# Local attention of a transformer on one NeuronCore: inverse roots of the q and k norms by a floor and a power on GpSimd

## The chip, the cores and the metric

One core of a Trainium2 chip. The metric is the device time of one execution in microseconds, from the profile of the device; the kernel is launched once, all inputs are in device memory. Three executions of the kernel before took 2864.89, 2855.14 and 2861.39 us, median 2861.39.

## What is computed

The whole program is a chain of eight blocks on x of 128 sequences of 64 tokens and 128 features: attentions and feed-forward blocks of several kinds. The last block has two layers, each a local attention followed by a gated feed-forward block. Only the local attention is touched. Cut to what matters:

```python
def _layer(x, wqkv, qs, ksc, wo, ...):          # HEADS = 8, DIM_HEAD = 64, WINDOW = 64, INNER = 512
    h = shift_token(x)                           # half of the features come from the token before
    q, k, v = jnp.split(h @ wqkv, 3, axis=-1)    # each split into 8 heads of 64
    q = l2norm(q) * qs                           # l2norm(t) = t / clip(norm(t), 1e-12)
    k = l2norm(k) * ksc
    q, k = rotary_xpos(q, k)
    o = local_attention(q, k, v)                 # causal softmax within the window of 64, times v
    x = x + o @ wo
```

A sequence is as long as a window, so a tile of 128 rows holds two whole sequences. For every row there are 16 norms (8 heads of q and 8 of k). The kernel needs the inverse square root of each sum of squares.

## The kernel before

The program runs as stages: the small attentions, the decoder layer, then for each of two layers `window_attention` (L1665) and `gated_ffn`. Within a stage each engine has its own hand-written queue of instructions, and engines wait for each other by semaphores: `wait_ge` on a count that the producer's `then_inc` raises. `hold` is such a wait followed by a tick of the engine's own counter. An engine works strictly in the order of its queue, so the order of the calls in its `step(i, n)` sets the order of the work.

The 8192 rows are 64 tiles of 128 rows, 16 groups of T = 4 tiles. `run_steps` calls `step` for every tile n, with eight steps in an iteration i and some before and after for the fill and the drain. In step n of TensorE (L2000 and below): the product of tile n+7 with the q and k weights (`queries_and_keys`, AHEAD = 7, matmuls at L1947), the scores of tile n+1 (`score`, L1906 and L1914), the values of tile n+5 (L1935), the transposes of the probabilities of tile n-2 (L1956), the output projection of tile n-3 (L1988), attention times values of tile n-2 (L1975), the transposes of the normalized q and k of tile n+2 (`transpose_heads`, L1964), and at some steps the transposes of the shifted input of a later group (L218, L2021). The product of q and k has one PSUM place (QK), which ScalarE squares (L1869) and VectorE reads twice, for the two table products of the rotation (L1839, L1844), before the next tile may overwrite it.

VectorE in step n: the row maximum and its subtraction of tile n (L1813, L1815), the sums of squares of tile n+6 (L1820, into `ss`), the sum of the exponentials and its reciprocal of tile n (L1825, L1830), the two table products of tile n+7 (L1839, L1844), the residual of tile n-3 (L1851). In the steps with n % 4 = 1, `roots(count)` puts the eleven small operations (NEWTON = 11) on 128x64 elements between these: a floor of the sums (L1787), a first guess of the inverse root by integer arithmetic on the bits (L1789), and three Newton steps of three operations each (L1792, L1794, L1796). They serve a whole group of four tiles: 4 x 16 sums for each of 128 rows. Each operation but the first waits for the one before it.

GpSimd in step n: at n % 4 = 3 a copy for a later group (L1751); the probabilities of tile n-1 times the reciprocal (`pn`, L1757); the rotated q and k of tile n+2 times the inverse roots y (`qkn`, L1768), which waits for the eleventh operation of the group; the sum of the two table products of tile n+6 (`sum`, L1773), which waits for L1844. TensorE's `transpose_heads` waits for qkn. Since the root of group g+1 is made in the step n = 4g+1, its first reader on GpSimd is qkn of tile 4(g+1) in the step n = 4g+2.

The operation that the change adds already stands elsewhere in the kernel: the layer norms take their inverse deviation by an addition and a power on GpSimd, on 128x4 elements (L203 and L205, L541 and L544, L1325 and L1328), with `mhalf`, a column of -0.5, as exponent.

Of the kernel before, what the change touches and what calls it, by code (L numbers as in the profile page):

```python
# [20 lines left out]
I32 = mybir.dt.int32  # L21
ALU = mybir.AluOpType
# [4 lines left out]
P = 128  # L27
TILES = BATCH * SEQ // P
T = 4
# [9 lines left out]
HEADS, HEAD_DIM = 8, 64  # L39
# [10 lines left out]
RSQRT_SEED = float(0x5F3759DF)  # L50
# [31 lines left out]
def transformer_program(nc, x, ctxT, mask1T, mask2T, weights, out):  # L82
    ctx = ExitStack()
    with ctx:
# [36 lines left out]
        def hold(eng, name, s, v):  # L121

            eng.wait_ge(s, v)
            eng.sem_inc(ticks[name], 1)
# [108 lines left out]
        def group_exists(i, m):  # L233
            return exists(i, m, 2, GROUPS)
# [44 lines left out]
        def gv(i, m):  # L279

            return 2 * i + (m + 1)
# [1383 lines left out]
        def window_attention(lyr):  # L1665

            wa = {n: sem("wa_" + n) for n in (
                "tab", "sh", "shr", "shl", "hTp", "hT", "qk", "pv", "sq", "va", "n2", "rot", "sum", "nw", "qkn", "qkTp", "qkT",
                "sc", "mx", "sub", "exp", "den", "rden", "pn", "pTp", "pT", "av", "o", "y", "Y")}
            lanes = range(LANES)  # L1670
            pre = f"F3_{lyr}_"
            with ExitStack() as c:
# [54 lines left out]
                def uv(i, k):  # L1727

                    return UNITS * i + (k + 1)
# [13 lines left out]
                with nc.Block() as block:  # L1743
                    @block.gpsimd
                    def _(pool):
                        def step(i, n):
                            g = n // T
                            if n % T == T - 1 and group_exists(i, g + 3):
                                if group_exists(i, g + 2):
                                    hold(pool, "pool", wa["hTp"], gv(i, g + 2))  # L1750
                                nc.gpsimd.tensor_copy(hs[:, :, 0:D // 2], group_rows(Y, i, g + 3)[:, :, 0:D // 2]  # L1751
                                                      ).then_inc(wa["shl"], 1)
                            k = n - 1
                            if tile_exists(i, k):
                                hold(pool, "pool", wa["rden"], uv(i, k))
                                p = pr[k % 4]
                                nc.gpsimd.tensor_tensor(p, p, rden[k % 2][:, :].unsqueeze(2).to_broadcast([P, 8, SEQ]),  # L1757
                                                        ALU.mult).then_inc(wa["pn"], 1)
                            k = n + 2
                            if tile_exists(i, k):  # L1760
                                m = k // T

                                hold(pool, "pool", wa["nw"], 2 * NEWTON * i + NEWTON * (m + 1))
                                hold(pool, "pool", wa["sum"], uv(i, k))
                                q = qk[m % 2][:, k % T, :].rearrange("p (n d) -> p n d", d=HEAD_DIM)
                                r = y_[m % 2][:, 2 * HEADS * (k % T):2 * HEADS * (k % T + 1)].unsqueeze(2).to_broadcast(
                                    [P, 2 * HEADS, HEAD_DIM])
                                nc.gpsimd.tensor_tensor(q, q, r, ALU.mult).then_inc(wa["qkn"], 1)  # L1768
                            k = n + AHEAD - 1
                            if tile_exists(i, k):  # L1770
                                hold(pool, "pool", wa["rot"], uv(i, k))
                                q = qk[k // T % 2][:, k % T, :]
                                nc.gpsimd.tensor_tensor(q, q, tb[k % 2][:, :], ALU.add).then_inc(wa["sum"], 1)  # L1773

                        run_steps(pool, UNITS, step)

                    @block.vector
                    def _(dve):
                        def inverse_root_step(i, m, k):

                            s = ss[m % 2][:, :, :].rearrange("p t n -> p (t n)")
                            y, t = y_[m % 2][:, :], t_[m % 2][:, :]
                            if k:
                                hold(dve, "dve", wa["nw"], 2 * NEWTON * i + (NEWTON * m + k))
                            if k == 0:
                                hold(dve, "dve", wa["n2"], uv(i, T * m + T - 1))
                                op = nc.vector.scalar_tensor_tensor(s, s, 1e-24, s, ALU.max, ALU.max)  # L1787
                            elif k == 1:
                                op = nc.vector.tensor_scalar(y.bitcast(I32), s.bitcast(I32), -0.5, RSQRT_SEED,  # L1789
                                                             ALU.mult, ALU.add)  # L1790
                            elif k % 3 == 2:
                                op = nc.vector.scalar_tensor_tensor(t, y, -0.5, y, ALU.mult, ALU.mult)  # L1792
                            elif k % 3 == 0:
                                op = nc.vector.tensor_tensor(t, t, s, ALU.mult)  # L1794
                            else:
                                op = nc.vector.scalar_tensor_tensor(y, t, 1.5, y, ALU.add, ALU.mult)  # L1796
                            op.then_inc(wa["nw"], 1)

                        def step(i, n):
                            g = n // T  # L1800
                            done = [0]

                            def roots(count):

                                if n % T == 1 and group_exists(i, g + 1):
                                    for k in range(done[0], min(done[0] + count, NEWTON)):
                                        inverse_root_step(i, g + 1, k)
                                    done[0] += count

                            S = SC.rearrange("p (n k) -> p n k", k=SEQ)  # L1810
                            if tile_exists(i, n):
                                dve.wait_ge(wa["sc"], uv(i, n))
# [5 lines left out]
                            if tile_exists(i, k):  # L1818
                                hold(dve, "dve", wa["sq"], uv(i, k))
                                nc.vector.tensor_reduce(ss[k // T % 2][:, k % T, :], sq[k % 2][:, :].rearrange(  # L1820
                                    "p (n d) -> p n d", d=HEAD_DIM), op=ALU.add, axis=AX).then_inc(wa["n2"], 1)
                                roots(1)
                            if tile_exists(i, n):
                                dve.wait_ge(wa["exp"], uv(i, n))
                                nc.vector.tensor_reduce(den[:, :], pr[n % 4], op=ALU.add, axis=AX).then_inc(wa["den"], 1)  # L1825
                                roots(2)
                                if tile_exists(i, n - 2):
                                    hold(dve, "dve", wa["pn"], uv(i, n - 2))
                                dve.wait_ge(wa["den"], uv(i, n))
                                nc.vector.reciprocal(rden[n % 2][:, :], den[:, :]).then_inc(wa["rden"], 1)  # L1830
                                roots(2)
                            k = n + AHEAD
                            if tile_exists(i, k):
                                src = QK.rearrange("p (n d) -> p n d", d=HEAD_DIM)
                                heads = lambda ap: ap.rearrange("p a h d -> p (a h) d")
                                if tile_exists(i, k - 2):
                                    hold(dve, "dve", wa["sum"], uv(i, k - 2))
                                hold(dve, "dve", wa["sq"], uv(i, k))
                                nc.vector.tensor_tensor(qk[k // T % 2][:, k % T, :].rearrange("p (n d) -> p n d", d=HEAD_DIM),  # L1839
                                                        src, heads(own_tab[:, :, :, :]), ALU.mult)  # L1840
                                roots(2)
                                hd = HEAD_DIM // 2
                                swapped = src.rearrange("p n (s d) -> p n s d", d=hd)[:, :, ::-1, :]
                                nc.vector.tensor_tensor(tb[k % 2][:, :].rearrange("p (n s d) -> p n s d", s=2, d=hd), swapped,  # L1844
                                                        heads(other_tab[:, :, :, :]).rearrange("p n (s d) -> p n s d", d=hd),
                                                        ALU.mult).then_inc(wa["rot"], 1)
                                roots(1)
                            k = n - 3
                            if tile_exists(i, k):
                                hold(dve, "dve", wa["y"], uv(i, k))  # L1850
                                nc.vector.tensor_tensor(tile_row(Y, i, k), V[:, 0:D], tile_row(Y, i, k), ALU.add  # L1851
                                                        ).then_inc(wa["Y"], 1)
                            roots(NEWTON)

                        run_steps(dve, UNITS, step)

# [467 lines left out]
```

## Time and profile before

| | |
|---|---|
| median of three executions | 2861.39 us |
| profiled execution, its own time | 2838.16 us |
| its span, first to last instruction | 2836.4 us |
| mean granted TensorE clock | 0.969 |
| TensorE matmul busy | 2550.1 us, 90% |
| VectorE busy | 1930.5 us, 68% |
| ScalarE busy | 1633.4 us, 58% |
| GpSimd busy | 1249.2 us, 44% |
| local attention of layer 0, of layer 1 (stretches) | 1379 to 1946 us, 2108 to 2676 us |

A page of the profile shows one execution. Busy times are those of instructions that compute; a busy TensorE is not one at its peak. The idle time that is named before an instruction is put down to the instruction of another engine that released it. The granted clock is 1.00 at 2.4 GHz and 0.50 at 1.2 GHz. In the rows below PE is TensorE, PEld its weight load, DVE VectorE, ACT ScalarE, POOL GpSimd; "out<-in" names the tiles, and xN is a count. A line of rows with "|" gives busy us and mean ns, then idle us before it with the releaser.

### The profile page before, as it was taken

Reading aid. Unit: us, or ns where it says so; the run is one execution under the profiler, and the core shown is the slowest. Engines: PE = TensorE matmul, PEld = TensorE weight load, DVE = VectorE, ACT = ScalarE, POOL = GpSimd, SP = SyncE. Lnnn points to the kernel's source line nnn. Section 1 sums busy time; section 2 is a strip of 40 time slices with the busy share of each in tenths; the row PEclk is TensorE's granted clock in tenths of the full one; section 3 lists DMA queues with packets and bytes.
Section 4 is the critical chain, followed back from the end, with each engine's and each line's share of the span. In section 5 each row is a group of like instructions: output and inputs, shape, how many; then the busy total and the mean of one; then the engine's idle time right before and its main releaser. Section 6 shows DMA issues by size and latency. Waiting matters only on the chain. (4 is left out here: it accounts for less than half of the span.)

```text
span 2836.4 us, 77753 instructions
## 1 busy us (share of the span) xinstructions
PE 2550.1 (90%) x29865; PEld 1763.7 (62%) x29865; DVE 1930.5 (68%) x5172; ACT 1633.4 (58%) x3092; POOL 1249.2 (44%) x1242
## 2 busy tenths in 40 slices
PE   4999999999999997999489999986977999999599
PEld 2777667777777775776156666664544666666455
DVE  3799876766665653777487888873437888888354
ACT  2677776666677664777255555554524555555353
POOL 2344332222232222666366666662106666666322
PEclk9999999999999997999699999998989999999899
DMA  3000100000000000000000000001100000000021
GB/s 111 13 17 17 28 24 25 24 24 17 13 17 13 13 6 16 20 21 9 20 2 2 0 0 0 0 2 31 29 27 1 2 0 0 0 0 2 20 59 49
DMA packets 58935, 47.93 MB, mean 17 GB/s; under 512 B 36000, under 2 KB 45344, under 8 KB 58400
## 3 DMA queue, kind: packets, MB, share of 16 engines
q1 hardware_dynamic: 58656, 44.10, 5.6%
q8 instruction: 189, 3.10, 0.5%
q14 instruction: 90, 0.74, 0.1%
HBM read 31.57 MB, written 4.19 MB: 13 GB/s over the span
## 5 line engine op out<-in xcount | busy, mean ns | idle before, releaser
L649 DVE TENSOR_REDUCE sa_nmx<-PS 128x16 f32<-128x1024 f32 x192 | 234.4, 1221 | 156.4 <-PE PS L970 156.2
L1947 PE MATMUL PS<-wa_wqkv,hT 128*128 128x512 f32 x512 | 264.7, 642 | 70.0 <-ACT hT L1891 35.6
L1773 POOL TENSOR_TENSOR wa_qk<-wa_qk,wa_tb 128x1024 f32<-128x1024 f32 x128 | 302.2, 2361 | 49.9 <-DVE wa_tb L1844 49.5
L1768 POOL TENSOR_TENSOR wa_qk<-wa_qk,wa_y 128x1024 f32<-128x1024 f32 x128 | 243.6, 1903 | 160.7 <-DVE wa_y L1796 160.7
L1757 POOL TENSOR_TENSOR h<-h,wa_rden 128x512 f32<-128x512 f32 x128 | 133.5, 1043 | 223.2 <-DVE wa_rden L1830 223.2
L852 ACT ACTIVATE Y<-PS 128x1024 f32<-128x1024 f32 x192 | 196.2, 1022 | 51.3 <-PE PS L992 47.2
L812 ACT ACTIVATE Y<-PS 128x1024 f32<-128x1024 f32 x192 | 196.3, 1022 | 49.1 <-PE PS L1009 45.4
L1839 DVE TENSOR_TENSOR wa_qk<-PS,wa_own_tab 128x1024 f32<-128x1024 f32 x128 | 156.7, 1224 | 84.6 <-ACT wa_sq L1869 81.1
L1009 PE MATMUL PS<-ident,Y 128*128 128x128 f32 x1536 | 213.9, 284 | 0.2 <-ACT Y L812 0.2
L1869 ACT ACTIVATE wa_sq<-PS 128x1024 f32<-128x1024 f32 x128 | 131.0, 1023 | 127.0 <-PE PS L1947 127.0
L1026 PEld LDWEIGHTS PS<-sa_vb,Y 128*64 128x64 f32 x6144 | 192.0, 140 | 19.4 <-issue 19.4
L1026 PE MATMUL PS<-sa_vb,Y 128*64 128x18 f32 x6144 | 201.7, 213 | 0.0
L1009 PEld LDWEIGHTS PS<-ident,Y 128*128 128x128 f32 x1536 | 172.6, 144 | 38.3 <-issue 38.3
L1947 PEld LDWEIGHTS PS<-wa_wqkv,hT 128*128 128x128 f32 x512 | 94.7, 202 | 156.9 <-issue 125.1
L1883 ACT ACTIVATE wa_oT<-PS 128x256 f32<-128x256 f32 x256 | 84.4, 381 | 173.5 <-PE PS L1975 173.5
L2184 PE MATMUL PS<-hT,gf_w 128*128 128x512 f32 (+1 forms) x384 | 180.8, 611 | 2.7 <-ACT hT L2162 1.9
L1914 PEld LDWEIGHTS PS<-wa_qkT 64*64 64x64 f32 x4096 | 130.9, 136 | 74.8 <-issue 74.8
L1988 PE MATMUL PS<-wa_wo,wa_oT 128*128 128x128 f32 x1024 | 146.8, 286 | 29.8 <-ACT wa_va L1873 28.0
L1873 ACT ACTIVATE wa_va<-PS 128x512 f32<-128x512 f32 x128 | 76.4, 597 | 162.1 <-PE PS L1935 161.9
L541 POOL TENSOR_SCALAR ve<-mv 128x4 f32<-128x4 f32 x96 | 18.6, 193 | 331.4 <-DVE mv L606 327.3
L1988 PEld LDWEIGHTS PS<-wa_wo,wa_oT 128*128 128x128 f32 x1024 | 123.9, 191 | 56.6 <-ACT wa_va L1873 54.7
L1887 ACT ACTIVATE wa_qkT<-PS 128x1024 f32<-128x1024 f32 x128 | 131.0, 1023 | 43.3 <-PE PS L1964 43.3
(291 smaller groups left out, 6038.7 us busy)
## 6 DMA issues: line engine op xcount, KB each, us to landing
sa_cg<-ctx_t SPq DMA_DIRECT2D x48, 256.0 KB, 2.8
sa_mraw<-mask_batch_t SPq DMA_DIRECT2D x32, 128.0 KB, 2.8
dl_cg<-ctx_t SPq DMA_DIRECT2D x16, 256.0 KB, 2.8
gf_hs<-Y SPq DMA_DIRECT2D x32, 128.0 KB
y_rows<-gf_xo SPq DMA_DIRECT2D x16, 256.0 KB, 2.3
gf_hs<-Y SPq DMA_DIRECT2D x64, 63.0 KB
wa_wqkv<-weights SPq DMA_DIRECT2D x2, 768.0 KB, 4.3
early<-weights SPq DMA_DIRECT2D x1, 1348.0 KB, 17.8
```

The lines of the kernel that those rows point to most:

```text
L649: nc.vector.tensor_reduce(nmx[u][:, :, :].rearrange("p r n -> p (r n)"), SC[u % 2].rearrange("p (n k) -> p n k", k=SEQ), op=ALU.max, axis= ...
L812: nc.scalar.activation(dst, src, ACT.Copy).then_inc(at[done], 1)
L852: nc.scalar.activation(pr[u], SC[u % 2], ACT.Exp, scale=SCALES[kind(g)]).then_inc(at[f"ex{u}"], 1)
L1009: op = nc.tensor.transpose(PTP[:, k * P:(k + 1) * P], pr[u][:, k * P:(k + 1) * P], ident[:, :])
L1026: op = nc.tensor.matmul(out_[SEQ * b:SEQ * (b + 1), t, pair, :], pT[u][:, r, t, m, SEQ * b:SEQ * (b + 1)], vb[g % 2][:, 4 * h_ + 2 * t + b ...
L1757: nc.gpsimd.tensor_tensor(p, p, rden[k % 2][:, :].unsqueeze(2).to_broadcast([P, 8, SEQ]), ALU.mult).then_inc(wa["pn"], 1)
L1768: nc.gpsimd.tensor_tensor(q, q, r, ALU.mult).then_inc(wa["qkn"], 1)
L1773: nc.gpsimd.tensor_tensor(q, q, tb[k % 2][:, :], ALU.add).then_inc(wa["sum"], 1)
L1839: nc.vector.tensor_tensor(qk[k // T % 2][:, k % T, :].rearrange("p (n d) -> p n d", d=HEAD_DIM), src, heads(own_tab[:, :, :, :]), ALU.mult)
L1947: op = nc.tensor.matmul(QK[:, j * INNER:(j + 1) * INNER], hT[k // T % 2][:, t * P:(t + 1) * P], wqkv[:, j * INNER:(j + 1) * INNER], start= ...
L1988: op = nc.tensor.matmul(V[:, 0:D], oT[k % 2][:, c_, :], wo[:, c_, :], start=(c_ == 0), stop=(c_ == 3))
L2184: op = nc.tensor.matmul(PS[0:n, pair(m, k) + j, :], w1[:, j * HID + at:j * HID + at + n], hT[m % 2][:, :], start=True, stop=True)
```

## The change

The eleven VectorE operations of a group go. GpSimd gets two in their place, at the end of its step with n % 4 = 1: a tensor_scalar that raises the 128x64 sums to at least 1e-24 (and multiplies by 1.0) into `t_`, and, after a wait for it, a tensor_tensor that raises `t_` to the power -0.5 into `y_`, with the column of -0.5 read 64 times over. The power is computed as such and not by the guess and three Newton steps. The semaphore "nw" is replaced by "floor" and "root"; qkn waits for "root". On VectorE nothing else moves.

```diff
@@ window_attention, gpsimd, step(i, n)
-                                hold(pool, "pool", wa["nw"], 2 * NEWTON * i + NEWTON * (m + 1))
+                                hold(pool, "pool", wa["root"], gv(i, m))
                                 hold(pool, "pool", wa["sum"], uv(i, k))
...
                                 nc.gpsimd.tensor_tensor(q, q, tb[k % 2][:, :], ALU.add).then_inc(wa["sum"], 1)
+                            if n % T == 1 and group_exists(i, g + 1):
+                                m = g + 1
+                                s = ss[m % 2][:, :, :].rearrange("p t n -> p (t n)")
+                                hold(pool, "pool", wa["n2"], uv(i, T * m + T - 1))
+                                nc.gpsimd.tensor_scalar(t_[m % 2][:, :], s, 1e-24, 1.0, ALU.max, ALU.mult).then_inc(wa["floor"], 1)
+                                pool.wait_ge(wa["floor"], gv(i, m))
+                                nc.gpsimd.tensor_tensor(y_[m % 2][:, :], t_[m % 2][:, :],
+                                                        mhalf[:, 0:1].to_broadcast([P, T * 2 * HEADS]), ALU.pow
+                                                        ).then_inc(wa["root"], 1)
@@ window_attention, vector
-                        def inverse_root_step(i, m, k):
...
-                            op.then_inc(wa["nw"], 1)
...
-                            def roots(count):
...
-                                roots(1)
...
-                                roots(2)
...
-                                roots(2)
...
-                                roots(2)
...
-                                roots(1)
...
-                            roots(NEWTON)
```

## Rows read from the trace of the kernel before

**Rows 1.** Busy us (xcount) of PE, PEld, DVE, ACT, POOL; PEclk; DMA share, GB/s.
```profile
1379.00:1454.00 75.00, 52.49 (x275) 24.90 (x276) 46.89 (x65) 23.81 (x32) 35.90 (x22) 0.78 0.00 1
1454.00:1890.00 436.00, 406.68 (x4948) 275.43 (x4949) 351.82 (x572) 242.66 (x402) 285.48 (x174) 1.00 0.00 1
2184.00:2620.00 436.00, 406.53 (x4974) 275.56 (x4976) 353.00 (x573) 242.45 (x402) 285.74 (x174) 1.00 0.00 1
```

**Rows 2.** What TensorE waited for, four groups (1471.9 to 1602.4): total, times, longest.
```profile
PE PS L1947 <- ACT hT L1891: 5.0, 4, 1.3
PE PS L1988 <- ACT wa_va L1873: 4.0, 16, 0.3
```

**Rows 3.** GpSimd: busy in one group of four tiles, then lines over four groups.
```profile
1479.90:1512.50 32.60, 21.27 (x13) 1.00 0.01 2
...
L1768 POOL TENSOR_TENSOR wa_qk<-wa_qk,wa_y 128x1024 f32<-128x1024 f32 x16 | 30.5, 1903 | 19.9 <-DVE wa_y L1796 19.9
L1757 POOL TENSOR_TENSOR h<-h,wa_rden 128x512 f32<-128x512 f32 x16 | 16.7, 1043 | 25.5 <-DVE wa_rden L1830 25.5
```

**Rows 4.** Timeline around the root step: start, us, engine, line, [idle before <-releaser].
```profile
1471.95 0.23 DVE L1787 SCALAR_TENSOR_TENSOR wa_ss<-wa_ss 128x64 f32<-128x64 f32 x1
...
1474.13 1.04 POOL L1757 TENSOR_TENSOR h<-h,wa_rden 128x512 f32<-128x512 f32 x1 [3.24 <-DVE wa_rden L1830]
...
1474.34 0.91 DVE L1796 SCALAR_TENSOR_TENSOR wa_y<-wa_t,wa_y 128x64 f32<-128x64 f32 x1
...
1479.94 1.90 POOL L1768 TENSOR_TENSOR wa_qk<-wa_qk,wa_y 128x1024 f32<-128x1024 f32 x1 [4.77 <-DVE wa_y L1796]
...
1486.47 1.09 PE L1964 MATMUL PS<-ident,wa_qk 128*128 128x128 f32 x8
...
1504.61 0.22 DVE L1787 SCALAR_TENSOR_TENSOR wa_ss<-wa_ss 128x64 f32<-128x64 f32 x1
```

**Rows 5.** VectorE's eleven operations by line, whole run: busy, mean ns, idle before.
```profile
L1796 DVE SCALAR_TENSOR_TENSOR wa_y<-wa_t,wa_y 128x64 f32<-128x64 f32 x96 | 40.8, 425 | 10.9 <-DVE wa_t L1794 1.8
...
L1794 DVE TENSOR_TENSOR wa_t<-wa_t,wa_ss 128x64 f32<-128x64 f32 x96 | 21.6, 224 | 10.1
...
L1792 DVE SCALAR_TENSOR_TENSOR wa_t<-wa_y 128x64 f32<-128x64 f32 x96 | 21.2, 221 | 5.9 <-DVE wa_y L1789 0.2
...
L1787 DVE SCALAR_TENSOR_TENSOR wa_ss<-wa_ss 128x64 f32<-128x64 f32 x32 | 9.8, 306 | 4.7 <-DVE wa_ss L1820 0.2
...
L1789 DVE TENSOR_SCALAR wa_y<-wa_ss 128x64 int32<-128x64 int32 x32 | 5.9, 184 | 0.0
```

**Rows 6.** GpSimd by line and shape, whole run: the power and simple operations.
```profile
L544 POOL TENSOR_TENSOR rstd<-ve,mhalf 128x4 f32<-128x4 f32 x96 | 97.2, 1012 | 8.0
...
L563 POOL TENSOR_SCALAR sa_kb<-sa_cg,early 128x512 f32<-128x512 f32 x64 | 43.4, 693 | 0.1
...
L573 POOL TENSOR_TENSOR sa_xb<-X,early 128x256 f32<-128x256 f32 x64 | 39.6, 641 | 0.0
...
L541 POOL TENSOR_SCALAR ve<-mv 128x4 f32<-128x4 f32 x96 | 18.6, 193 | 331.4 <-DVE mv L606 327.3
...
L1344 POOL TENSOR_TENSOR dl_n<-dl_n,early 128x512 f32<-128x512 f32 x16 | 17.5, 1091 | 0.0
```

**Rows 7.** Timeline of the fill in layer 0's stage, columns as in rows 4.
```profile
1412.70 1.95 PE L1947 MATMUL PS<-wa_wqkv,hT 128*128 128x512 f32 x4 [1.39 <-DVE wa_tb L1844]
...
1412.73 2.35 POOL L1773 TENSOR_TENSOR wa_qk<-wa_qk,wa_tb 128x1024 f32<-128x1024 f32 x1 [4.99 <-DVE wa_tb L1844]
...
1418.90 3.62 PE L1947 MATMUL PS<-wa_wqkv,hT 128*128 128x512 f32 x4 [3.38 <-DVE wa_tb L1844]
...
1421.76 1.90 POOL L1768 TENSOR_TENSOR wa_qk<-wa_qk,wa_y 128x1024 f32<-128x1024 f32 x1 [6.69 <-DVE wa_y L1796]
...
1446.02 3.63 PE L1947 MATMUL PS<-wa_wqkv,hT 128*128 128x512 f32 x4 [2.03 <-DVE wa_tb L1844]
...
1453.92 1.09 PE L1964 MATMUL PS<-ident,wa_qk 128*128 128x128 f32 x8
```

More of the change, by code:

```diff
@@ L1667, in window_attention @@
             wa = {n: sem("wa_" + n) for n in (
-                "tab", "sh", "shr", "shl", "hTp", "hT", "qk", "pv", "sq", "va", "n2", "rot", "sum", "nw", "qkn", "qkTp", "qkT",
+                "tab", "sh", "shr", "shl", "hTp", "hT", "qk", "pv", "sq", "va", "n2", "rot", "sum", "floor", "root", "qkn", "qkTp", "qkT",
                 "sc", "mx", "sub", "exp", "den", "rden", "pn", "pTp", "pT", "av", "o", "y", "Y")}
@@ L1778, in _ @@
                     def _(dve):
-                        def inverse_root_step(i, m, k):
[L1781 to L1796, printed above, removed]
-                            op.then_inc(wa["nw"], 1)
                         def step(i, n):
                             g = n // T
-                            done = [0]
-                            def roots(count):
[L1805 to L1808, printed above, removed]
                             S = SC.rearrange("p (n k) -> p n k", k=SEQ)
```

## The prediction

> **What bounds the kernel now.** I read first the table of busy time over stretches: the fill of layer 0's local attention stage, its middle, and the middle of layer 1's. In the middle of the stage of layer 0 (1454 to 1890 us) TensorE is busy 406.68 of 436 us, its granted clock 1.00, VectorE 351.82, GpSimd 285.48; layer 1 repeats it from 2184 to 2620 us, where TensorE has 406.53 us [rows 1]. So the matmul engine is the bound in the middle. Next the waits of TensorE in four groups of that middle: it waits 5.0 us for the copy of hT and 4.0 us for that of the values, both on ScalarE; VectorE and GpSimd are not in the list [rows 2]. One group of four tiles takes 32.6 us: the floor of the old chain (L1787) starts at 1471.95 and again at 1504.61 us [rows 4].
>
> GpSimd is busy 21.27 of the 32.6 us of a group, in 13 instructions [rows 3]. Its idle time is 25.5 + 19.9 = 45.4 us in four groups, 11.3 us a group, ended by rden and by y, both from VectorE [rows 3].
>
> **What the change removes.** The eleven VectorE operations are groups of 32 or 96 instructions, 99.3 us in both layers together, 3.1 us for each of the 32 groups [rows 5]. In the middle I cost their removal at nothing: TensorE covers it, and it waits for no VectorE result there. If that cover were gone it would be worth up to 3.1 us a group. Where TensorE does wait for VectorE is the fill. Two steps of it hold part of the chain: the QK matmuls at 1418.90 waited 3.38 us and those at 1446.02 waited 2.03 us for the second table product (L1844); both then took 3.6 us at the half clock, where those at 1412.70 took 1.95 [rows 7]. Two of the small operations lie between the two table products, two more before them. The gain is between 0 and about 4 us a layer (2 us of waiting, 1.7 us of half clock once, 0.3 us of waiting for the first qkn), 0 to 8 us in all.
>
> Some of these are long only beside GpSimd's work: an L1796 took 0.91 us at 1474.34, while GpSimd had L1757, where its like, L1792 and L1794, average 0.22 [rows 4, 5]. The 99.3 us hold that already.
>
> **What it adds.** Per group one floor, one wait and one power go at the end of GpSimd's step n with n mod 4 = 1, behind sum(n+6). Queued behind them are pn(n), qkn(n+3) and sum(n+7); qkn(n+3) is what TensorE transposes at 1486.47 in the step after the root [rows 4].
>
> The floor is a tensor_scalar of 128x64: 193 ns at 128x4 and 693 ns at 128x512 give 0.98 ns a column, so 0.25 us [rows 6]. The handover from floor to power I put at 0.1 us, an estimate; the idle time of 8.0 us before 96 powers bears it out (0.08 each) [rows 6].
>
> The power is the unknown term. The trace has it only at 128x4: 1012 ns [rows 6]. A tensor_tensor of simple operations takes 641 ns at 256 columns and 1091 at 512, so 1.76 ns a column and 0.19 us of fixed cost [rows 6]. The power has 0.82 us above that for 4 columns. Lower end: all of it is paid once, and 60 more columns cost 0.1 us, together 1.1 us. Upper end: all of the 1012 ns scales with columns, 16.2 us. In between, fixed cost like that of other instructions and 0.2055 us a column: 0.19 + 64 x 0.2055 = 13.3 us. I take 13.3 us. The nearest row for a fixed cost on this engine is 0.19 us, in two different operations, and nothing in the trace shows an instruction with 0.8 us of set-up. [...]
>
> The Trainium skill, GPSIMD Engine Reference, section Performance pitfalls for Q7 kernels, says that a dependent fp32 chain costs 4 cycles for each operation on it, column by column, unless it is unrolled. No row here can show the inside of the power; by that rule the cost grows with columns, as I take it.
>
> **The sum.** GpSimd's work for a group becomes 21.3 + 0.25 + 0.1 + 13.3 = 35.0 us against 32.6: it becomes the bound, by **2.4 us a group**. The same from the path: the floor can start at 1472.0 (ss is ready then), the power ends at 1485.7, pn(n) takes 1.0 and qkn(n+3) 1.9, so it is ready at 1488.6, and TensorE wants it at 1486.47 [rows 4]: 2.2 us late. Below 11.0 us of power nothing is late by either count. VectorE's relief gives nothing back, since VectorE then waits more.
>
> In the fill: GpSimd ends sum(3) at 1415.08 [rows 7], floor and power end at 1428.7, so qkn(0) starts there and not at 1421.76 [rows 7]. Up to the second root it has the work of a group less three pn of 1.04 us, 21.3 - 3.1 = 18.2 us [rows 3], because the first tiles have no probabilities yet: the second floor starts at 1446.9, its power ends at 1460.5, and with pn and qkn(4) the result is there at 1463.4, where TensorE now uses it at 1453.92 [rows 7]. So the shift is 9.5 us at group 1. The removed DVE time of the fill is inside that number. For groups 2 to 15 it is 14 x 2.4 = 33.6 us more. Per layer 43 us, in two layers **+86 us**. The store, the small attentions, the decoder and the gated stages are untouched: 0.
>
> The profiled execution took 2838.2 us, span 2836.4, so the sum made against it gives 2924. The median of the three runs, 2861.4, lies 0.8% above the profiled one; on that level the forecast is **2947 us**. Each microsecond of power above 11 is worth 16 us a layer, 32 in all. From 11.8 us of power (the power having a larger fixed cost) to 14.5 us this case spans 2895 to 2985 us.
>
> **Rivals.**
> - **The power is mostly fixed cost** (not slower). Mechanism: 64 columns pass in one pipelined loop. At 1.1 us the floor and power end at 1473.5, before pn(n) is wanted at 1474.13, and y is ready about 6 us earlier than now [rows 4]; anything up to 11.0 us hides in the 11.3 us that GpSimd idles. What is left is the relief of the fill, 0 to 8 us: 2853 to 2861, I would say 2856. For it: the only row is at 4 columns, and simple operations on this engine do have small slopes. Against it: 0.8 us of set-up has no like in the trace. The turn is at 11.0 us, that is 0.17 us a column. The Trainium skill, GPSIMD Engine Reference, section Elementwise, side-by-side cycle accounting, puts a two-input operation at about 2.6 cycles a column at 1.2 GHz; for a power this would be 1.01 + 60 x 0.0022 = 1.14 us, an estimate from that page. For add and multiply the trace agrees (1.76 ns a column from the rows); for the power no row shows it.
> - **In full proportion, or the clock falls too** (much slower). At 16.2 us GpSimd needs 37.9 us a group, 5.3 over: with the fill 9.5 + 2 x 2.9 = 15.3, and 15.3 + 14 x 5.3 = 89.5 a layer, 2861 + 179 = 3040. Or TensorE, idle 2.4 us more in one piece in each group, is granted 1.2 GHz after each such wait, as at 1446.02 behind 2.03 us of idle time [rows 7]: 3.63 - 1.95 = 1.7 us each, at most 48 us in 28 groups: 2995. Against the clock: GpSimd would be the bound then, and TensorE has slack in the other steps.
> - **VectorE was the bound after all** (faster). If all 3.1 us a group came off the path, 99 us. Against it: no wait of TensorE for VectorE in the middle [rows 2]. Only in the fill something is left, and its upper bound is 8 us, about 0.28%.
>
> **How the numbers follow.** About 0.3%, 8.6 us, is what a measurement of this kernel can tell from no change. My forecast case (11.3 to 14.5 us of power) gets 0.44, the case above it 0.10, so slower 0.54. Power short enough to hide, with the fill giving 0 to 8 us, gets 0.39. Faster by more than the bound, 0.07: it needs the whole relief of the fill and some of the middle. The 80% range must hold the hidden case and the forecast: 2850 to 3010, which leaves out part of the last two cases.
>
> **What would show it.** Right: the row of the 128x64 power near 13 us; y's wait gone from GpSimd's list and GpSimd over 95% busy in the middle of both stages; TensorE waiting about 2.4 us a group at L1964 for GpSimd's qkn; a group of 35 us; VectorE's busy time down by about 99 us and its idle time up; the other stages as before. Wrong: a power under 11 us and groups still of 32.6 us. If the power is 13 us and groups are not longer, my count of GpSimd's queue is wrong; if groups are much over 35 us, the clock row of the middle will tell whether TensorE fell to its lower level.

## The result, and the profile after

The changed kernel takes 2859.9 us, median of 20 executions (2852.87 to 2910.97), the kernel before 2844.09 us in 20 (2832.72 to 2879.82). The ratio is 1.0058 with a 95% interval of 1.0032 to 1.0084: slower by about 16 us. I forecast slower by 86. The sign is right, the size is five times too large. That 2859.9 us lies inside my range of 2850 to 3010, and even inside the 2853 to 2861 of the rival, is luck: both were built on 2861.4 us for the kernel before, the median of three executions, and twenty have 2844.1.

The page of the profile after. Its execution took 2879.66 us, 20 us over the median; those lie in the first stages, which the change does not touch, so from here on I compare stretches within the two attention stages. "Before" is the profiled execution of the kernel before:

```profile
span 2877.9 us, 76935 instructions
...
PE 2584.4 (90%) x29865; PEld 1787.4 (62%) x29865; DVE 1846.9 (64%) x4820; ACT 1633.1 (57%) x3092; POOL 1596.0 (55%) x1306
```

The stretch from 100 to 1090 us, before the attention stages: first after, then before. The granted clock is 0.96 against 0.99.

```profile
100.00:1090.00 990.00, 975.91 (x13045) 705.10 (x13043) 696.52 (x2238) 692.64 (x1379) 309.08 (x460) 0.96 0.06 18
```

```profile
100.00:1090.00 990.00, 966.06 (x13246) 700.85 (x13246) 703.80 (x2270) 699.37 (x1394) 312.14 (x466) 0.99 0.06 18
```

GpSimd's lines in the changed kernel, whole run, for comparison with [rows 3] and [rows 6] (busy us, mean ns, idle before):

```profile
L1780 POOL TENSOR_TENSOR wa_y<-wa_t,mhalf 128x64 f32<-128x64 f32 x32 | 337.4, 10543 | 2.7
...
L1768 POOL TENSOR_TENSOR wa_qk<-wa_qk,wa_y 128x1024 f32<-128x1024 f32 x128 | 244.3, 1908 | 0.6 <-POOL wa_y L1780 0.6
...
L1757 POOL TENSOR_TENSOR h<-h,wa_rden 128x512 f32<-128x512 f32 x128 | 134.2, 1048 | 39.2 <-DVE wa_rden L1808 39.2
...
L1778 POOL TENSOR_SCALAR wa_t<-wa_ss 128x64 f32<-128x64 f32 x32 | 13.8, 432 | 14.7 <-DVE wa_ss L1800 14.4
```

The power takes **10.54 us**, not 13.3, and the floor 0.43, not 0.25. In the whole run before, GpSimd had waited 160.7 us for y (L1796) and 223.2 us for rden; the first is 0.6 us now, the second 39.2.

Fill and middle of layer 0 in the changed kernel (columns as in rows 1), from the first product of q and k on:

```profile
1405.50:1501.10 95.60, 69.00 (x465) 36.77 (x465) 54.25 (x60) 34.17 (x50) 71.20 (x33) 0.83 0.00 1
1501.10:1892.40 391.30, 364.45 (x4440) 247.02 (x4440) 285.95 (x384) 216.11 (x361) 384.55 (x181) 1.00 0.00 1
```

And the same work in the kernel before:

```profile
1382.90:1472.20 89.30, 66.71 (x465) 35.18 (x465) 60.73 (x83) 33.97 (x50) 49.12 (x28) 0.84 0.00 1
1472.20:1863.50 391.30, 364.40 (x4440) 246.99 (x4440) 316.47 (x516) 217.00 (x361) 255.37 (x156) 1.00 0.00 1
```

The number of matmuls (465, then 4440) shows that both rows hold the same work: 12 tiles in the fill, 48 in the middle. **The middle is as long as before**, to a tenth of a microsecond, though GpSimd went from 255 to 385 us of 391: it is 98% busy and still hides. The fill grew from 89.3 to 95.6 us. TensorE's waits in the fill of the changed kernel (total, times, longest):

```profile
PE PS L1921 <- DVE wa_tb L1820: 13.2, 6, 3.7
PE PS L1938 <- POOL wa_qk L1768: 8.0, 2, 4.2
```

Before, the same two were these:

```profile
PE PS L1947 <- DVE wa_tb L1844: 17.1, 7, 3.7
...
PE PS L1964 <- POOL wa_qk L1768: 0.3, 1, 0.3
```

So the waits for VectorE fell by 3.9 us, and the waits for GpSimd's qkn rose by 7.7, in two pieces of 4.2 and 3.8. Together that is 3.8 us more of waiting. Most of the rest of the fill's 6.3 us is in the two rows above: TensorE is busy 69.00 instead of 66.71 us with the same 465 matmuls, at a mean granted clock of 0.83 instead of 0.84. Not all of the 3.9 us is VectorE's relief: with a cheap power (experiment 3) these waits fall by only 2.2, so the rest lies hidden under the new waits. The two waits for qkn are the two roots of the fill. The first, on the timeline:

```profile
1435.71 0.44 POOL L1778 TENSOR_SCALAR wa_t<-wa_ss 128x64 f32<-128x64 f32 x1
...
1436.23 10.54 POOL L1780 TENSOR_TENSOR wa_y<-wa_t,mhalf 128x64 f32<-128x64 f32 x1
...
1447.05 1.90 POOL L1768 TENSOR_TENSOR wa_qk<-wa_qk,wa_y 128x1024 f32<-128x1024 f32 x1 [0.28 <-POOL wa_y L1780]
...
1449.01 1.97 PE L1938 MATMUL PS<-ident,wa_qk 128*128 128x128 f32 x8 [4.24 <-POOL wa_qk L1768]
```

The transposes behind the wait took 1.97 us, the half clock, where they take 1.09 at full clock [rows 4]: the idle time cost its length and a stretch at 1.2 GHz behind it.

A third place is the drain, from the start of the last product of q and k to the last residual: 58.4 and 58.2 us in the two layers before, 60.4 and 60.4 after. The root of the last group, in layer 0:

```profile
1924.90 10.54 POOL L1780 TENSOR_TENSOR wa_y<-wa_t,mhalf 128x64 f32<-128x64 f32 x1
...
1935.41 1.04 POOL L1757 TENSOR_TENSOR h<-h,wa_rden 128x512 f32<-128x512 f32 x1
...
1936.41 1.90 POOL L1768 TENSOR_TENSOR wa_qk<-wa_qk,wa_y 128x1024 f32<-128x1024 f32 x1
...
1938.37 1.47 PE L1938 MATMUL PS<-ident,wa_qk 128*128 128x128 f32 x8 [2.02 <-POOL wa_qk L1768]
```

There TensorE has no more products of q and k to make, its steps are shorter, and the same power no longer hides. The drain of the kernel before had a wait of its own at this root, for VectorE's subtraction of the row maximum (L1815), which stood behind operations of the old chain. The waits that differ and the sums of layer 0's drain, before and then after:

```profile
PE PS L1906 <- ACT wa_qkT L1887: 6.0, 5, 1.2
PE PS L1906 <- DVE h L1815: 2.2, 1, 2.2
...
1886.30:1944.70 58.40, 45.47 (x739) 35.91 (x737) 27.00 (x57) 26.47 (x49) 20.55 (x15) 0.97 0.01 2
```

```profile
PE PS L1880 <- ACT wa_qkT L1861: 7.2, 6, 1.2
PE PS L1938 <- POOL wa_qk L1768: 2.0, 1, 2.0
...
1915.20:1975.60 60.40, 46.51 (x739) 36.94 (x737) 24.30 (x46) 26.37 (x49) 34.50 (x18) 0.94 0.01 2
```

So the change took one wait out of the drain and put another in: 1.0 us more of waiting, and 1.0 us more for the same 739 matmuls at a lower mean clock. Fill 6.3 and 5.8, drain 2.1 and 2.2: 16.4 us. The medians differ by 15.8, and the interval of the ratio allows 9 to 24.

Outside these stretches one more differs: from the last residual of layer 0 to the first product of layer 1, 169.3 us before, 171.5 in this execution and 171.3 in another of the changed kernel, with a mean clock of 0.89 instead of 0.92. Its instructions are the same. Whether the change brings this about is not shown; the run with the old chain at both ends (below) has 170.3.

### The profile page after: what moved, and what is told of

The parts are those of the page before. It is cut to its first block and busy times, and to the rows that moved or that the text cites. A ratio compares the mean times of both kernels' runs of the same rounds, so it can differ in the third digit from the quotient of the medians.

```text
span 2877.9 us, 76935 instructions
## 1 busy us (share of the span) xinstructions
PE 2584.4 (90%) x29865; PEld 1787.4 (62%) x29865; DVE 1846.9 (64%) x4820; ACT 1633.1 (57%) x3092; POOL 1596.0 (55%) x1306
## 5 line engine op out<-in xcount | busy, mean ns | idle before, releaser
L1780 POOL TENSOR_TENSOR wa_y<-wa_t,mhalf 128x64 f32<-128x64 f32 x32 | 337.4, 10543 | 2.7
L1009 PE MATMUL PS<-ident,Y 128*128 128x128 f32 x1536 | 220.9, 290 | 0.2 <-ACT Y L812 0.2
L1026 PEld LDWEIGHTS PS<-sa_vb,Y 128*64 128x64 f32 x6144 | 198.2, 144 | 20.0 <-issue 20.0
L1026 PE MATMUL PS<-sa_vb,Y 128*64 128x18 f32 x6144 | 207.7, 216 | 0.0
L1009 PEld LDWEIGHTS PS<-ident,Y 128*128 128x128 f32 x1536 | 178.6, 148 | 39.9 <-issue 39.9
L1857 ACT ACTIVATE wa_oT<-PS 128x256 f32<-128x256 f32 x256 | 84.5, 382 | 174.4 <-PE PS L1949 174.4
L1938 PE MATMUL PS<-ident,wa_qk 128*128 128x128 f32 x1024 | 143.3, 284 | 19.5 <-POOL wa_qk L1768 19.5
```

Of the source, the lines that this page charges most:

```text
L1009: op = nc.tensor.transpose(PTP[:, k * P:(k + 1) * P], pr[u][:, k * P:(k + 1) * P], ident[:, :])
L1026: op = nc.tensor.matmul(out_[SEQ * b:SEQ * (b + 1), t, pair, :], pT[u][:, r, t, m, SEQ * b:SEQ * (b + 1)], vb[g % 2][:, 4 * h_ + 2 * t + b ...
L1780: nc.gpsimd.tensor_tensor(y_[m % 2][:, :], t_[m % 2][:, :], mhalf[:, 0:1].to_broadcast([P, T * 2 * HEADS]), ALU.pow).then_inc(wa["root"], 1)
```

## The experiments

Each was run beside the kernel before on the same chip. Single executions scatter by 10 us and more in the untouched first stages, so the verdicts rest on the stretches of an attention stage, which repeat within about a microsecond:

| kernel | fill, 12 tiles: layer 0, layer 1 | middle, 48 tiles | drain | ratio to before |
|---|---|---|---|---|
| before | 89.3, 89.0 | 391.3, 391.3 | 58.4, 58.2 | 1 |
| the changed kernel | 95.6, 94.9 | 391.4, 391.4 | 60.4, 60.4 | 1.0058 (1.0032 to 1.0084) |
| the same, run again | 95.8, 95.0 | 391.4, 391.3 | 60.4, 60.4 | 1.0083 (1.0040 to 1.0126) |
| power of 72 columns | 98.5, 98.1 | 402.0, 402.1 | 62.8, 62.0 | 1.0158 (1.0090 to 1.0226) |
| power of 80 columns | 101.5, 101.6 | 423.8, 424.0 | 63.9, 64.2 | 1.0342 (1.0277 to 1.0407) |
| power of 4 columns | 84.5, 84.9 | 391.4, 391.4 | 55.9, 55.9 | 0.9953 (0.9911 to 0.9995) |
| chain in the first two groups | 88.8, 89.1 | 391.4, 391.4 | 60.4, 60.4 | 1.0025 (0.9995 to 1.0055) |
| chain at both ends | 89.0, 88.6 | 391.3, 391.4 | 58.4, 56.8 | 0.9997 (0.9957 to 1.0036) |
| first group tile by tile | 91.5, 90.5 | 391.4, 391.4 | 60.4, 60.4 | 1.0043 (1.0002 to 1.0085) |
| root on ScalarE | 85.4, 85.3 | 391.4, 391.4 | 55.9, 55.9 | 0.9957 (0.9925 to 0.9988) |

Fill and middle are differences of the starts of the q and k products of tiles 0, 12 and 60; the drain runs from the start of the 64th product to the end of the last residual.

**1. The cost of the power by itself.** A series on scratch data ahead of the first stage:

```diff
+                for l, c in enumerate((1, 2, 4, 8, 16, 32, 64, 128)):
+                    nc.gpsimd.tensor_tensor(pout[l][:, 0:c], pin[:, 0:c], mhalf[:, 0:1].to_broadcast([P, c]), ALU.pow)
+                nc.gpsimd.tensor_scalar(pout[8][:, 0:64], pin[:, 0:64], 1e-24, 1.0, ALU.max, ALU.mult)
+                nc.gpsimd.tensor_tensor(pout[9][:, 0:64], pin[:, 0:64], mhalf[:, 0:1].to_broadcast([P, 64]), ALU.mult)
```

> The changed kernel with a series ahead of its first stage that only measures: powers of 1, 2, 4, 8, 16, 32, 64 and 128 columns, then a floor and a multiply of 64 columns, all on GpSimd, all on scratch data. Theory (the cost of the power grows with its columns): from 1.012 us at 4 and 10.54 us at 64 the slope is 0.159 us a column and the fixed part 0.38 us, so 0.54, 0.69, 1.01, 1.65, 2.92, 5.46, 10.5 and 20.7 us. Rival (columns are worked off in blocks, so the cost goes in steps): two neighbouring sizes below 16 cost the same, and the 4 columns were the dear case. Whatever the curve, my forecast's fixed part of 0.19 us is tested by the first size.

GpSimd's lines by shape in that stretch (mean ns before the last bar):

```profile
L178 POOL TENSOR_TENSOR pout<-pin,mhalf 128x128 f32<-128x128 f32 x1 | 20.7, 20720 | 0.0
...
L178 POOL TENSOR_TENSOR pout<-pin,mhalf 128x64 f32<-128x64 f32 x1 | 10.5, 10514 | 0.0
...
L178 POOL TENSOR_TENSOR pout<-pin,mhalf 128x16 f32<-128x16 f32 x1 | 2.9, 2888 | 0.0
...
L178 POOL TENSOR_TENSOR pout<-pin,mhalf 128x4 f32<-128x4 f32 x1 | 1.0, 1001 | 0.0
...
L178 POOL TENSOR_TENSOR pout<-pin,mhalf 128x2 f32<-128x2 f32 x1 | 0.7, 702 | 0.0
L178 POOL TENSOR_TENSOR pout<-pin,mhalf 128x1 f32<-128x1 f32 x1 | 0.6, 561 | 0.4 <-DVE causal_bf L188 0.4
...
L179 POOL TENSOR_SCALAR pout<-pin 128x64 f32<-128x64 f32 x1 | 0.4, 431 | 0.1
L180 POOL TENSOR_TENSOR pout<-pin,mhalf 128x64 f32<-128x64 f32 x1 | 0.3, 293 | 0.1
```

It is a straight line within 0.1 us: from 64 to 128 columns (20.720 - 10.514) / 64 = 0.159 us a column, and 10.514 - 64 x 0.159 = 0.34 us of fixed cost (0.40 by the power of one column). No two neighbouring sizes cost the same, so the columns are not worked off in blocks. The theory of a cost by columns holds; the fixed part is about double the 0.19 us that I borrowed from simple operations. A power of 64 columns costs 36 times a multiply of 64 (0.293 us).

**2. A dearer power: 72 and 80 columns.** Spare columns that nobody reads, one instruction as before:

```diff
-                y_ = [sb(f"y{l}", [P, T * 2 * HEADS]) for l in lanes]
+                y_ = [sb(f"y{l}", [P, 80]) for l in lanes]
...
-                                                        mhalf[:, 0:1].to_broadcast([P, T * 2 * HEADS]), ALU.pow
+                                                        mhalf[:, 0:1].to_broadcast([P, 80]), ALU.pow
```

> The changed kernel with 8 spare columns in each of its powers, 11.8 us instead of 10.5; the spare columns are not used. Theory (the power hides only while GpSimd's work of a group fits into TensorE's 32.6 us): GpSimd idles only about 0.8 us a group in the changed kernel, so a group becomes 33.1 us, 0.45 longer, and the time grows by 18 us against the changed kernel (28 x 0.45, and 1.3 for each of the two roots of the fill in two layers). Rival (groups are still bounded by TensorE, there is slack beyond GpSimd's idle time): groups stay at 32.6 us and only the fill grows, by about 5 us.

> The same with 16 spare columns, a power of 13.1 us, near the 13.3 us of my forecast. Theory: a group becomes 34.3 us, 1.7 longer, and the time grows by 58 us against the changed kernel, TensorE waiting for qkn once a group. Rival (slack elsewhere takes it up): groups stay at 32.6 us, growth about 10 us. This tests the sum of the forecast apart from its wrong price.

The powers took 11.86 and 13.12 us. From one power to the next, every group of layer 0's middle but the last took 33.5 us with 72 columns, and with 80 columns eight of them 34.8 us, where the changed kernel has 32.6. My formula for GpSimd's work of a group, 21.3 + 0.25 + 0.1 + the power, gives 33.5 and 34.8 (0.2 more with the floor's true 0.43). So the queue was counted rightly, and at its bound GpSimd sets the length of a group. I had expected 33.1 and 34.3 here, from GpSimd's idle time in the changed kernel, and that was too low; so was the whole, 18 and 58 us over the changed kernel, where the stretches of the table grew by 31 and 85. TensorE's waits in four groups with 80 columns:

```profile
PE PS L1940 <- POOL wa_qk L1770: 8.4, 4, 2.2
PE PS L1923 <- ACT hT L1867: 5.0, 4, 1.3
PE PS L1964 <- ACT wa_va L1849: 4.0, 16, 0.3
```

The second number is the count: one wait of 2.1 us a group for qkn, where I forecast one of 2.2 to 2.4. Four groups of layer 0's middle took 36.3 to 36.5 us instead of 34.8; the clock row of the middle has 0.98 instead of 1.00:

```profile
1484.00:1904.00 420.00, 369.35 (x4395) 246.49 (x4395) 283.32 (x380) 213.76 (x356) 411.99 (x178) 0.98 0.00 1
```

1.6 us each is the price of a half clock that I had put at 1.7 in the rival. But the rival had it behind each wait, and a wait for qkn of about 2.1 us came in all twelve groups of this middle, so two thirds of them were not followed by it. Why those four were is open. In whole the kernel with 80 columns is 1.0342 of the kernel before, 97 us. For 13.1 us of power my sum gives 2 x (9.1 + 14 x 2.2) = 80; missing from it are the drain (5.5 to 6 us a layer here), about 3 us a layer in the fill (12.2 and 12.6 instead of 9.1) and the half clock in the middle.

**3. A cheap power: 4 of the 64 columns.** The other 60 inverse roots are left out and stand at 1.0.

```diff
-                                nc.gpsimd.tensor_tensor(y_[m % 2][:, :], t_[m % 2][:, :],
-                                                        mhalf[:, 0:1].to_broadcast([P, T * 2 * HEADS]), ALU.pow
+                                nc.gpsimd.tensor_tensor(y_[m % 2][:, 0:4], t_[m % 2][:, 0:4],
+                                                        mhalf[:, 0:1].to_broadcast([P, 4]), ALU.pow
```

> The changed kernel with the power on 4 of the 64 columns, 1.0 us; the other 60 inverse roots are left out and stand at 1.0. Theory (what the change costs is the latency of the power in the fill of each layer, and VectorE's eleven operations cost only there): the fill loses its waits for GpSimd, and both the relief of VectorE and that show: 4 to 8 us below the kernel before, groups in the middle 32.6 us as before. Rival (VectorE's operations cost in the middle): groups shorter than 32.6 us, and tens of us below. Rival (the 16 us come from elsewhere than the fill): no better than the changed kernel.

Fill 4.7 and 4.1 us shorter than before, drain 2.5 and 2.3, middle the same: 13.7 us, and 0.9953 of the time. This is what freeing VectorE is worth when nothing is given back, more than the 4 to 8 us that I expected. TensorE's wait for the table product fell less than that, from 17.1 to:

```profile
PE PS L1923 <- DVE wa_tb L1822: 14.9, 7, 3.7
```

The rest of the 4.7 us is clock. The row of this fill, to be held against that of the kernel before above:

```profile
1375.30:1459.90 84.60, 64.32 (x465) 34.23 (x465) 54.26 (x60) 34.14 (x50) 52.32 (x33) 0.89 0.00 1
```

The same 465 matmuls keep TensorE busy 64.32 us instead of 66.71, with a mean granted clock of 0.89 instead of 0.84: 2.4 us. The drain lost its wait of 2.2 us for VectorE, and its clock is 1.00 throughout.

**4. The changed kernel again.** No edit.

> The changed kernel once more, as the yardstick of this call. 1.003 to 1.008 of the kernel before; from the first to the last product of q and k about 6 us more than before in each local attention stage, groups of 32.6 us.

The ratio, 1.0083, lies at the upper edge of what I expected, and the stretches are those of the first time; the profiled execution of this run had a span of 2853.4 us. Its first product of q and k started 24.7 us earlier (1380.8 against 1405.5), so the longer time of the other one does belong to the stages before.

**5. The old chain in the first two groups.**

```diff
+        def in_fill(i, m):
+            return isinstance(i, int) and 2 * i + m < 2
...
-                            if n % T == 1 and group_exists(i, g + 1):
+                            if n % T == 1 and group_exists(i, g + 1) and not in_fill(i, g + 1):
```

> The changed kernel with the old chain of eleven VectorE operations for the first two groups of each layer and floor and power on GpSimd for the other 14. Theory (the whole loss lies in the fill, where the power stands in the way of the first q and k): the time of the kernel before, 1.000 within 0.002, and 503 us from the first to the last product of q and k as before. Rival (some of the loss is in the middle or behind the stage): still 5 us or more above the kernel before.

The fill is back at 88.8 and 89.1 us, the drain stays at 60.4, and the ratio is 1.0025 where I expected 1.000 within 0.002. So the loss in the fill comes from the two powers there, and there was some behind them too: the rival was right about the drain, and the theory about the fill.

**6. The old chain at both ends.** As 5, and the old chain for the last group as well:

```diff
-            return isinstance(i, int) and 2 * i + m < 2
+            return isinstance(i, int) and (2 * i + m < 2 or 2 * i + m == GROUPS - 1)
```

> As the run with the old chain in the first two groups, and the old chain in the last group of each layer too; floor and power for the other 13. Theory (the 2.1 us by which each drain grew come from the last power, which stands in front of pn and qkn when TensorE's steps have got short): drain back at 58.3 us, and all of the stage as before. Rival (the drain is longer for another reason): 60.4 us again.

Drain 58.4 and 56.8 us, ratio 0.9997. With 13 of the 16 powers left in each layer the time is that of the kernel before. The three powers at the ends carry the whole loss. Layer 1's drain is 1.4 us shorter than in the kernel before, and that is the clock: TensorE has the same waits in both, the same 739 matmuls, and 1.4 us less of busy time. Before, and then this run:

```profile
2617.15:2675.35 58.20, 45.31 (x739) 35.83 (x737) 26.98 (x57) 26.47 (x49) 20.54 (x15) 0.97 0.01 2
```

```profile
2617.85:2674.65 56.80, 43.93 (x739) 34.83 (x737) 27.07 (x57) 26.47 (x49) 23.60 (x16) 1.00 0.01 2
```

The wait of 2.17 us for VectorE (L1815 before) was followed by half clock in one and not in the other.

**7. The first group tile by tile.** Four floors and powers of 16 columns, each behind GpSimd's `sum` of its tile:

```diff
+                            k = n + AHEAD - 1
+                            if tile_exists(i, k) and first_group(i, k // T):
+                                m, own = k // T, slice(2 * HEADS * (k % T), 2 * HEADS * (k % T + 1))
+                                hold(pool, "pool", wa["n2"], uv(i, k))
...
+                                nc.gpsimd.tensor_tensor(y_[m % 2][:, own], t_[m % 2][:, own],
+                                                        mhalf[:, 0:1].to_broadcast([P, 2 * HEADS]), ALU.pow
+                                                        ).then_inc(wa["root0"], 1)
```

> The changed kernel with the root of the first group of each layer made tile by tile: four floors and four powers of 16 columns, each as soon as its tile's sums are there, in steps in which GpSimd idles about 5 us of 7.5. Theory (the loss is the latency of the first root, and the queue behind it makes the second late): qkn(0) starts some 7 us earlier than with the change, near 1418 on the clock of the profile of before, the second root starts when its sums are ready, and the loss is gone: 0 to 3 us below the kernel before. Rival (the second root's 10.5 us alone cost the loss, as it stands in front of qkn(4)): half or more of the 12 us stays.

The first qkn starts right behind a power of 2.92 us, and no wait of TensorE for it is left. One wait remains in the fill, for the second root:

```profile
PE PS L1955 <- POOL wa_qk L1775: 3.8, 1, 3.8
```

Fill 91.5 and 90.5 us: 4.3 to 4.5 of the 5.8 to 6.3 us are won back. I expected all of it, and 0 to 3 us below the kernel before; both the second root and the drain were left out of that. The rival, half or more staying because of the second root, is wrong for the fill in its share, but it has the place right. The tenth product of q and k starts 61.1 and 59.3 us after the first one, 2.0 and 3.9 us sooner than in the kernel before (63.1 and 63.2), and by the thirteenth, behind the second root, this lead has become a lag of 2.3 and 1.5 us. The second root alone costs 4 to 5 us a layer, and VectorE's relief ahead of it pays for part. With the drain, about half of the 16.4 us stays.

**8. The root on ScalarE.** One floor on VectorE, a logarithm and an exponential with scale -0.5 on ScalarE, no power:

```diff
+                        nc.scalar.preload_act_table_set("natural_log_exp_and_others")
...
+                            if n % T == 1 and group_exists(i, g + 1):
+                                m = g + 1
+                                act.wait_ge(wa["floor"], gv(i, m))
+                                nc.scalar.activation(t_[m % 2][:, :], t_[m % 2][:, :], ACT.Ln).then_inc(wa["log"], 1)
+                                act.wait_ge(wa["log"], gv(i, m))
+                                nc.scalar.activation(y_[m % 2][:, :], t_[m % 2][:, :], ACT.Exp, scale=-0.5
+                                                     ).then_inc(wa["root"], 1)
```

> The root on ScalarE: one floor on VectorE, then a logarithm and an exponential with scale -0.5 on ScalarE, each on 64 columns, between the exponential of tile n and the squares of tile n+7, with one activation table that holds both, loaded once a stage. Theory (all that can be won is the relief of VectorE at both ends of a stage, as the run with a power of 4 columns bounds it): 494 to 501 us from the first to the last product of q and k against 503 before, a drain of 56 against 58, middle unchanged at 391.4 us, so 0.993 to 0.998 of the kernel before. Rival (ScalarE's order of work costs more than VectorE's relief gives): the squares come later in each root step and groups get longer than 32.6 us.

ScalarE's lines for it:

```profile
L1841 ACT ACTIVATE wa_y<-wa_t 128x64 f32<-128x64 f32 x32 | 8.2, 256 | 1.0
...
L1839 ACT ACTIVATE wa_t<-wa_t 128x64 f32<-128x64 f32 x32 | 8.2, 256 | 8.6 <-DVE wa_t L1796 8.5
...
L1829 ACT ACT_TABLE_LOAD x2 | 2.6, 1283 | 31.1 <-PEq L1705 31.1
```

Two activations of 0.26 us do what a power of 10.54 us did. The ratio is 0.9957 (0.9925 to 0.9988), 12 us faster than the kernel before: **it beats both kernels**, and its stretches give back 12.5 of the 13.7 us that a power of 4 columns showed to be there. The table of both functions is loaded twice in the whole run (x2), once a layer. The Trainium skill, ScalarE: Activation LUTs, section Table sets: the hidden batching unit, says that this set holds logarithm and exponential together; the trace agrees, since no load stands between the 32 pairs.

## Why the prediction was right and wrong

- **"Slower."** Right, and not by the case that I forecast. The power costs by the column and GpSimd's queue stands between the norms and TensorE's transposes, as in the sum; but the sum had four fifths of the loss in the middle, where there is none. All that the attention stages lose lies at their ends.
- **The price of the power, 13.3 us.** This is the step that failed. I took 0.19 us of fixed cost and put all else of the 1012 ns on four columns, 0.2055 us each. Measured: 0.34 us and 0.159 us. One shape cannot give two numbers, and the error of 0.05 us a column was multiplied by 64.
- **2.4 us a group in the middle.** A step that stands on that price. At 10.54 us GpSimd needs 21.3 + 0.43 + 0.1 + 10.54 = 32.4 us a group, and TensorE 32.6. The power fell 0.2 to 0.5 us short of the turn, and 28 x 2.4 = 67 of the 86 us vanished. The turn at 11.0 us of power was right: 10.54 hides, and 11.86 gives groups of 33.5 us, 0.9 too long, which puts the turn at 11.0. On a slope of 32 us for each microsecond, an error of a quarter in one price makes most of the forecast.
- **The fill, 9.5 us a layer.** With the true prices of power and floor, 2.6 us less for each root, the same steps give 9.5 - 5.2 = 4.3; measured 6.3 and 5.8. The sum held no time at half clock, and in the fill of layer 0 the same matmuls took 2.3 us longer. That this is what it lacked is an argument from the size; no run separates it.
- **"Anything up to 11.0 us hides ... 2853 to 2861", in the rival.** Wrong. That was the turn of the middle. In the fill the same numbers give another: floor and power start at 1415.1 and the first qkn began at 1421.76, so a power of more than 6.3 us is late there. A power between the two turns costs at the ends and hides in the middle, and the measured kernel lies just there. I had priced the fill only for the dear case.
- **"The store ... and the gated stages are untouched: 0."** No instruction of them changed, but layer 0's gated stage, with what leads to the next product of q and k, took 2 us longer in both profiles of the changed kernel, at a lower mean clock. And the drain of the attention stage itself was not in the sum. It costs 2.1 us a layer.
- **The relief of VectorE, 0 to 8 us.** Too small: 13.7 us with a cheap root. Its place was right for the fill (4.7 and 4.1 us), and the drain was missing again: there TensorE did wait for VectorE, once for 2.2 us.
- **The rule on the fp32 chain.** The Trainium skill, GPSIMD Engine Reference, section Performance pitfalls for Q7 kernels, puts 4 cycles a column on a dependent fp32 chain, and by it I took the cost to grow with the columns. It does; whether the power is such a chain inside, no run shows.
- **The rule of 2.6 cycles a column.** The Trainium skill, same page, section Elementwise, side-by-side cycle accounting, would have given 1.14 us (an estimate from that page), and the power took 10.54: it does not hold for the power. I wrote that for add and multiply the trace agrees. It does only roughly: 1.76 ns a column from the rows, against 2.17 ns by that figure. The multiply of 64 columns took 0.293 us, and 0.19 + 64 x 0.00176 gives 0.30.

## What to carry to other kernels

When the term that decides is known at one size, say at which value the answer turns before choosing one, and when the estimate lies near that value, forecast both sides of it: here an error of a quarter in the price made four fifths of the forecast. A pipelined stage has three such turns, in the fill, in the middle and in the drain; work that hides in a long steady step can be late at both ends, where steps are shorter or nothing is there to cover it. And a busy share of 98% on an engine that is off the path costs nothing, while the same instruction at the ends of two layers cost 16 us. The ends are also where a relief shows: the old chain, which cost nothing in the middle, cost 13.7 us there.

## What the runs showed that I had not expected

- A power on GpSimd is a straight line in the columns: 0.56 us for one, 0.70 for two, 20.7 for 128.
- On the same engine a floor (maximum and multiply, tensor_scalar) of 64 columns takes 0.43 us, more than a two-operand multiply of 64 columns (0.29 us), and more than the 0.25 us that I worked out from a row of multiply and add.
- The first product of q and k started anywhere between 1375.3 and 1406.0 us in the profiled executions (those of the series and of 72 columns aside), behind stages in which these kernels are the same. The mean granted clock from 100 to 1090 us moves along: 0.99 in the six that started before 1384, 0.96 or 0.97 in the three that started after 1401. The 48 tiles of the middle of the attention stage repeat at 391.3 to 391.4 us in every kernel that TensorE bounds. For changes of half a percent the stretch was the better instrument, and the ratio over many executions confirmed its sum.
